# Last stage of a four-layer kernel: six places for gathered planes, two pairs' last products moved into the last attention, normalisation roots in later steps

**Trace summary.** The page is one execution under the profiler, slowest core; times in us unless marked ns, Lnnn a source line. Parts: engine busy times, 40 slices in busy tenths (PEclk is TensorE's granted clock), DMA queues, the critical chain, the costliest instruction groups (busy, mean ns, idle before and its releaser), DMA issues.

```text
span 684.2 us, 8110 instructions
## 1 busy us (share of the span) xinstructions
PE 604.8 (88%) x2616; PEld 240.1 (35%) x2616; DVE 516.2 (75%) x837; ACT 376.6 (55%) x668; POOL 396.4 (58%) x252
## 2 busy tenths in 40 slices
PE   3695888888779997999989999999999799988967
PEld 1332333322263331233434434344444344422322
DVE  6986899999954555788858878787887878838623
ACT  2378689998652250317466584756658346554400
POOL 3453777888702050203977959598795855982131
PEclk9898999999999997999999999999999989988999
DMA  9840000000006553331204021040401201446195
GB/s 333 341 193 0 1 0 0 0 0 0 0 1 160 129 138 85 85 73 27 66 1 92 1 59 34 1 93 1 92 1 39 55 0 62 174 150 223 37 384 223
DMA packets 20803, 57.44 MB, mean 84 GB/s; under 512 B 5144, under 2 KB 5272, under 8 KB 19608
## 3 DMA queue, kind: packets, MB, share of 16 engines
q1 hardware_dynamic: 16880, 42.61, 20.2%
q0 software_dynamic: 2304, 8.79, 3.7%
q10 hardware_dynamic: 1584, 5.59, 3.1%
HBM read 14.62 MB, written 21.57 MB: 53 GB/s over the span
## 4 chain that ended last, share of the span: by engine, by line
PE 58%; DVE 20%; issue 7%; ACT 5%; POOL 4%; DMA 4%; SPq 1%; DVEq 0%; POOLq 0%; ACTq 0%
PE PS L1697 16%; PE PS L1684 10%; PE PS L1662 9%; PE PS L1573 5%; DVE RB L484 3%; DMA R<-planes,IDX 3%; PE PS L1582 2%; PE PS L1800 2%; DVE SM L700 2%; PE PS L1651 2%; PE PS L1716 2%; DVE RB L560 2%; DVE SM L464 2%; DVE RB L567 1%; DVE PS L552 1%
## 5 line engine op out<-in xcount | busy, mean ns | idle before, releaser
L700 DVE TENSOR_REDUCE SM<-PS 128x1 f32<-128x512 f32 x256 | 165.1, 684 | 63.8 <-PE PS L1662 63.4
L1146 ACT ACTIVATE RB<-PS 128x512 f32<-128x512 f32 x256 | 138.8, 594 | 94.1 <-PE PS L1684 92.8
L1379 POOL TENSOR_TENSOR RB<-RB 128x1024 f32<-128x1024 f32 x60 | 141.1, 2371 | 11.9 <-DVE RB L729 10.3
L1684 PE MATMUL PS<-R 98*128 98x512 f32 x256 | 97.4, 461 | 7.5 <-ACT RB L1146 7.5
L1662 PE MATMUL PS<-R 96*128 96x512 f32 x256 | 89.1, 420 | 12.1 <-DVE SM L700 6.0
L1697 PE MATMUL PS<-RB 128*64 128x512 f32 x320 | 88.9, 639 | 0.0
L1684 PEld LDWEIGHTS PS<-R 98*128 98x128 f32 x256 | 39.8, 193 | 93.6 <-ACT RB L1146 53.1
L1500 PE MATMUL PS<-RA,W 128*128 (+1 forms) x128 | 62.8, 635 | 8.8 <-DVE RB L560 5.4
L1662 PEld LDWEIGHTS PS<-R 96*128 96x128 f32 x256 | 48.8, 193 | 48.3 <-DVE SM L700 23.7
L1379 POOL TENSOR_TENSOR EX<-EX,RB 128x1024 f32<-128x1024 f32 x24 | 56.4, 2370 | 7.2 <-ACT RB L1146 6.6
L1697 PE MATMUL PS<-RB,RA 128*64 128x512 f32 x192 | 53.5, 637 | 0.0
(11 more groups left out here) (183 smaller groups left out, 968.3 us busy)
## 6 DMA issues: line engine op xcount, KB each, us to landing
R<-WS SPq DMA_DIRECT2D x72, 128.0 KB, 2.4
planes<-R SPq DMA_DIRECT2D x8, 1089.0 KB
planes<-RA SPq DMA_DIRECT2D x7, 1023.5 KB, 3.9
X<-x SPq DMA_DIRECT2D x8, 512.0 KB, 7.2
RB<-RB SPq DMA_DIRECT2D x32, 128.0 KB, 4.0
RB<-RB ACTq DMA_DIRECT2D x14, 280.5 KB, 4.2
out<-X SPq DMA_DIRECT2D x7, 512.0 KB, 8.7
R<-R SPq DMA_DIRECT2D x20, 128.0 KB, 2.5
```

Of the source, the lines that this page charges most:

```text
L700: v.tensor_reduce(MX[:, par, tile, h:h + 1], bank(2 + h), AX.X, ALU.max)\
L1146: act(slot[:, h * HALF:(h + 1) * HALF], bank(4 + h), ACT.Exp).then_inc(s["p_ready"], 1)
L1379: i = g.tensor_tensor(out, out, PT[j % SLOTS][par], ALU.add)
L1684: mm(bank(4 + h), stack(b, par, 1)[0:98, j * P:(j + 1) * P], stack(b, par, 0)[0:98, h * HALF:(h + 1) * HALF]).then_inc(s["t_mm"], 1)
```

**Timings so far.**

| | before |
|---|---|
| median of 3 runs | 685.36 us (684.53 to 686.55) |
| the profiled execution | 686.06 us, span 684.2 us |
| busy share of the span: PE, DVE, ACT, POOL | 88%, 75%, 55%, 58% |
| PE busy in 400 to 540 us (attentions in their steady course) | 140.0 of 140 us |
| PE busy in 600 to 605, 615 to 625 and 655 to 665 us | 2.44, 7.26 and 5.20 us |
| DMA's mean busy share in 655 to 665 us | 1.00 |
| granted TensorE clock, mean of the span | 0.962 |

**Task.**

```python
x = x + _L2_conv_ref(_gn(x), ...)
x = x + _L3_conv_ref(_gn(x), ...)

def _L2_conv_ref(x, w1, b1, a1, w2, b2, a2, wa, ba, aa):
    ...
    score = jnp.einsum('nci,ncj->nij', e1, e2)        # 1024 x 1024 for each image
    score = jax.nn.softmax(score, axis=2)
    out = jnp.einsum('nij,ncj->nci', score, asm)

def _L3_conv_ref(x, theta_s, w_dw, w_pw):
    ...                                               # each channel shifted by its own (y, x)
    s = z1 * (1 - dy) * (1 - dx) + z2 * (1 - dy) * dx + z3 * dy * (1 - dx) + z4 * dy * dx
    s = s * w_dw[None, :, None, None]
    return jnp.einsum('bchw,oc->bohw', s, w_pw)
```

**Modification.**

- The windows get six places of 2211 columns: five in R and one in RB. Pairs 0 and 4 share a place, and pairs 1 and 5; every other pair has its own. Pairs 6 and 7 use columns of R that are free when the last attention's scores are done.
- `pointwise3` of pairs 0 and 1 comes behind steps 2 and 9 of the last attention, in banks 2 and 3; `add3` of both moves between VectorE's additions of that attention.
- Pairs 0 to 3 are normalised for layer 3 by ScalarE in steps 8, 10, 12 and 14 of the attention of pair 6; before, GpSimd did it between its additions.
- The roots of batches GN3B and GN3C move from steps 1 and 10 of the last attention to steps 4 and 13.
- In the attentions of pairs 0 to 6 a step begins with `rows` of the next pair and not with `scores`. SyncE stores pair 0 before it writes plane 6.

```diff
--- before.py
+++ after.py
@@ -261,18 +261,37 @@
         G3P = RA.rearrange("p a n -> p (a n)")[:, 2 * L:2 * L + HH * ROW]
         G3 = G3P.rearrange("p (y x) -> p y x", x=ROW)[:, :, 0:WW]
         ZEROS = R[:, 0:PAD].bitcast(F32)
-        SLOTS3 = 3
+        SLOT3 = 2 * WIN + ROW
+        PLACES = [2, None, 3, 4, 2, None, 0, 1]
+        KINDS = sorted({m for m in PLACES if m is not None})
+
+        def slot(m):
+
+            return KINDS.index(PLACES[m]) if PLACES[m] is not None else len(KINDS)
+
+        def slot_before(m):
+
+            return max([q for q in range(m) if PLACES[q] == PLACES[m]], default=None)
+
+        def windows(m):
+
+            if PLACES[m] is None:
+                return RB[:, 13 * L:13 * L + SLOT3]
+            return R[:, PLACES[m] * SLOT3:(PLACES[m] + 1) * SLOT3].bitcast(F32)
 
         def window(m, k):
 
-            at = 4 * L + (2 * (m % SLOTS3) + k) * WIN
-            return R[:, at:at + WIN].bitcast(F32)
+            return windows(m)[:, k * WIN:(k + 1) * WIN]
 
         def shifted(m, k, dy, dx):
 
-            at = 4 * L + (2 * (m % SLOTS3) + k) * WIN + dy * ROW + dx
-            flat = R[:, at:at + BANDROWS * ROW].bitcast(F32)
+            at = k * WIN + dy * ROW + dx
+            flat = windows(m)[:, at:at + BANDROWS * ROW]
             return flat.rearrange("p (y x) -> p y x", x=ROW)[:, :, 0:WW]
+
+        def bank3(p):
+
+            return 4 if p % 2 == 0 and p >= 2 else 2
 
         def plane_of(p):
 
@@ -325,7 +344,7 @@
             zeros_set cleared theta_in base_set index_done taps_set pads_set g3_ready plane_in
             pw_mm res_done stored""".split()
         s = {n: ctx.enter_context(nc.semaphore(n)) for n in names}
-        gathered = [ctx.enter_context(nc.semaphore("gathered%d" % k)) for k in range(SLOTS3)]
+        gathered = [ctx.enter_context(nc.semaphore("gathered%d" % k)) for k in range(len(KINDS) + 1)]
         x_in = [ctx.enter_context(nc.semaphore("x_in%d" % p)) for p in range(PAIRS)]
 
         block = ctx.enter_context(nc.Block())
@@ -409,13 +428,22 @@
             stacked(2, 2)
             for q in range(3, PAIRS):
                 stacked(q, q % 3)
-            for p in range(PAIRS - 1):
+            def plane_written(p):
+
                 sp.wait_ge(s["g3_ready"], p + 1)
                 sp.dma_start(plane_of(p)[:, 0:KEPT], G3P[:, 0:KEPT]).then_inc(s["plane_in"], 16)
 
-            for p in range(PAIRS - 1):
+            def stored(p):
+
                 sp.wait_ge(s["res_done"], 2 * p + 2)
                 sp.dma_start(od[:, p, :], X[:, p, :]).then_inc(s["stored"], 16)
+
+            for p in range(PAIRS - 2):
+                plane_written(p)
+            stored(0)
+            plane_written(PAIRS - 2)
+            for p in range(1, PAIRS - 1):
+                stored(p)
             for h in range(2):
                 sp.wait_ge(s["res_done"], 2 * PAIRS - 1 + h)
                 sp.dma_start(half(od, PAIRS - 1, h), half(X, PAIRS - 1, h)).then_inc(s["stored"], 16)
@@ -888,23 +916,35 @@
                 i.then_inc(s["add_dve"], 1)
                 v.wait_ge(s["add_dve"], j - 1)
 
+            def add3(p):
+
+                v.wait_ge(s["pw_mm"], p + 1)
+                for k in range(2):
+                    v.tensor_tensor(half(X, p, k), bank(bank3(p) + k), half(X, p, k), ALU.add)\
+                        .then_inc(s["res_done"], 1)
+
             q = PAIRS - 2
             coefs3(GN3B)
             shift3(GN3B)
             for par in range(2):
                 add_first(PAIRS - 1, 1, par)
             v.wait_ge(s["first_added"], 2 * PAIRS)
-            for h in range(2):
-                scaled(q, h)
-                residual(q, h)
             add(2)
+            scaled(q, 0)
+            residual(q, 0)
+            add3(0)
+            scaled(q, 1)
+            residual(q, 1)
+            add(3)
             end_stats(q, 0)
             link(end_stats(q, 1))
             coefs3(GN3C)
-            add(3)
+            add(4)
             shift3(GN3C)
-            for j in (4, 5, 6, 7):
-                add(j)
+            add(5)
+            add3(1)
+            add(6)
+            add(7)
             q = PAIRS - 1
             for h in range(2):
                 scaled(q, h)
@@ -918,14 +958,7 @@
             v.tensor_scalar(G3, X[:, q, :].rearrange("p (y x) -> p y x", x=WW), SC[:, q:q + 1], SH[:, q:q + 1],
                             ALU.mult, ALU.add).then_inc(s["g3_ready"], 1)
 
-            def add3(p):
-
-                v.wait_ge(s["pw_mm"], p + 1)
-                for k in range(2):
-                    v.tensor_tensor(half(X, p, k), bank(2 + 2 * (p % 2) + k), half(X, p, k), ALU.add)\
-                        .then_inc(s["res_done"], 1)
-
-            for p in range(PAIRS):
+            for p in range(2, PAIRS):
                 add3(p)
 
 
@@ -1223,9 +1256,21 @@
                 link(act(SC[:, lo:hi], VAR[:, lo:hi], ACT.Ln, scale=0.5, bias=EPSC))
                 act(SC[:, lo:hi], SC[:, lo:hi], ACT.Exp, scale=-0.5).then_inc(s["root_done"], 1)
 
-            for p in range(1, PAIRS - 1):
+            def normed3(m):
+
+                if m == 0:
+                    a.wait_ge(s["coef_ready"], GN3A + 1)
+                    a.wait_ge(s["pads_set"], 1)
+                    a.wait_ge(s["index_done"], 1)
+                need(a, s["plane_in"], 16 * m)
+                act(G3, X[:, m, :].rearrange("p (y x) -> p y x", x=WW), ACT.Identity, scale=SC[:, m:m + 1],
+                    bias=SH[:, m:m + 1]).then_inc(s["g3_ready"], 1)
+
+            for p in range(1, PAIRS - 2):
                 attend(p, p % 3, extra={13: lambda: root3(GN3A)} if p == 5 else {})
-            late = {1: lambda: root3(GN3B), 10: lambda: root3(GN3C)}
+            attend(PAIRS - 2, 0, extra={8: lambda: normed3(0), 10: lambda: normed3(1), 12: lambda: normed3(2),
+                                        14: lambda: normed3(3)})
+            late = {4: lambda: root3(GN3B), 13: lambda: root3(GN3C)}
             attend(PAIRS - 1, 1, lead=False, extra=late)
             for h in range(2):
                 product_out(PAIRS - 1, h)
@@ -1362,11 +1407,15 @@
             def gather(m):
 
                 g.wait_ge(s["plane_in"], 16 * (m + 1))
-                need(g, s["pw_mm"], m + 1 - SLOTS3)
+                if m == 0:
+                    g.wait_ge(s["index_done"], 1)
+                    g.wait_ge(s["t_mm"], 32 * (PAIRS - 2))
+                if slot_before(m) is not None:
+                    g.wait_ge(s["pw_mm"], slot_before(m) + 1)
                 for k in range(2):
                     g.indirect_dma_start(window(m, k), None, planes[m],
                                          bass.IndirectOffsetOnAxis(IDX[:, k:k + 1].bitcast(mybir.dt.uint32), 0))\
-                        .then_inc(gathered[m % SLOTS3], 16)
+                        .then_inc(gathered[slot(m)], 16)
 
             def sums(p, between={}):
 
@@ -1415,23 +1464,23 @@
                 if p < PAIRS - 2:
                     sums(p)
                 elif p == PAIRS - 2:
-                    g.wait_ge(s["coef_ready"], GN3A + 1)
-                    g.wait_ge(s["index_done"], 1)
-                    g.wait_ge(s["t_mm"], 32 * p)
-                    sums(p, {2: lambda: normed3(0), 3: lambda: normed3(1), 4: lambda: normed3(2),
-                             5: lambda: normed3(3), 6: lambda: gather(0)})
-
-
+                    sums(p, {6: lambda: gather(0)})
+
+            g.wait_ge(s["pv_done"], 2 * CHUNKS * (PAIRS - 2))
+            gather(1)
+            g.wait_ge(s["t_mm"], 32 * (PAIRS - 1))
+            gather(2)
+            gather(3)
             g.wait_ge(s["coef_ready"], GN3B + 1)
             normed3(4)
-            g.wait_ge(s["t_mm"], 32 * (PAIRS - 1))
-            gather(1)
-            gather(2)
             normed3(5)
+            gather(4)
             g.wait_ge(s["coef_ready"], GN3C + 1)
             normed3(6)
-            for m in range(3, PAIRS):
-                gather(m)
+            gather(5)
+            g.wait_ge(s["t_mm"], 32 * PAIRS)
+            gather(6)
+            gather(7)
 
 
         @block.tensor
@@ -1721,16 +1770,41 @@
 
                 products(p, b, CHUNKS - 2 + n // 2, n % 2)
 
-            def attend(p, b, lead=True, lag=True, first=False):
+            def pointwise3(p):
+
+                t.wait_ge(gathered[slot(p)], 32 if slot_before(p) is None else 64)
+                if p == 0:
+                    t.wait_ge(s["taps_set"], 4)
+                    t.wait_ge(s["s_read"], 32 * PAIRS)
+                elif p == 1:
+                    t.wait_ge(s["res_done"], 2)
+                elif p == 2:
+                    t.wait_ge(s["p_ready"], 32 * PAIRS)
+                else:
+                    t.wait_ge(s["res_done"], 2 * p - 2)
+                for tap in range(4):
+                    dy, dx = divmod(tap, 2)
+                    for k in range(2):
+                        for src in range(2):
+                            image = src ^ k
```

(38 more changed lines are left out.)

**Effect.** Faster: a run takes 2.6% less time than it did.

The changed kernel takes 668.53 us, the median of four runs (665.80 to 671.05), against 685.17 us for the kernel before; the ratio is 0.974, with a 95% interval of 0.971 to 0.977. That is 17 us, about 2.5%. A second set of runs gave 669.39 us against 686.38 us, ratio 0.975 (0.972 to 0.977). The profiled execution took 671.05 us, with a span of 669.2 us.

A forecast was written before the change was run, and what follows sets the result against it. The prediction took places for gathers as the end's bound: last plane at about 650 us, four pairs until 666.1 (other path 667), 3.9 us to the end, span 670.5, time 671.7, plus 1.3 for normalisations: 673 us, 666 to 681.

The forecast's parts named there:

- The end is bound by places: At the end, gathers sat 27.0 us behind pointwise matmuls; with six places, seven gathers no longer stand behind the last plane.
- The last attention ends where it did: Last attention: ends near 642 us, losing ScalarE's statistics waits but taking in 7.29 us of matmuls and other waits.
- up to 11.3 us: ScalarE's waits for statistics that the last attention loses, with one of them outside it.
- The wait for pair 0's gather: At step 2 of the last attention: a new wait of 2 to 3 us.
- Moving the products: Products of pairs 0 and 1 go into the last attention: 7.29 us of matmuls leave the end.
- Two paths that end together: At the end: TensorE's four pairs from about 651.5 until 666.1 us; the last plane's write, gather and products until 667.
- A wrong sign inside the sum: ScalarE's four normalisations in the attention before the last, each waiting for the previous plane: 1.3 us added.
- Rows ahead of scores are worth nothing: Order inside a step of the attentions: worth nothing where PE is already busy throughout.

**Why the prediction was right.**

The prediction was 673 us, 666 to 681; the kernel takes 668.5 us, 17 us less than before. The main cause is that TensorE, which bounds the last part of the kernel, stands less and no longer runs at the lower granted clock. From GpSimd's first addition for pair 6 to the end of the span took 112.4 us before and 96.9 us after. In these, with nearly the same matmuls, TensorE was idle for 17.3 us before and 7.7 after, and busy for 95.1 us before and 89.2 after. Two sorts of stops went:

- Stops for the last gathers. Before, they stood behind matmuls and landed in a crowd: TensorE stood 5.4 us for them (4.80 and 0.58), and its next 32 matmuls took 5.2 us instead of 3.8. In the changed kernel all gathers but the last pair's have left by 642 us, and TensorE stands for none of them after the last attention. The last plane is written when it was (649.6 us, 650.1 before).
- Stops inside the last attention, when ScalarE waited for statistics. With the later roots alone the kernel was 8 us faster and this attention's stretch 8.8 us shorter: 3.6 us of idle time and 5.2 us of matmuls that had run slower.

The steps of the prediction, one by one:

- **"The end is bound by places": right as the state of the kernel before, but only about a third of the gain hangs on it alone.** The prediction took the gathers' waits for a free place as what bounds the end. With three places put back into the changed kernel it took 674.7 us, 5 to 6 us more. Six places with neither the later roots nor the moved products gave 675.8 us, 10 us less than before; this kernel also kept the normalisations on ScalarE and the rows first, and of its gain only 4.3 us lie behind the last softmax sums. The parts do not add up. Later roots alone, in the kernel before, gave 8 us (678.2 against 685.8); with the roots put back early in the changed kernel it took 668.1 us, no more: ScalarE waited 5.3 us again, but TensorE had pair 1's products to do meanwhile.
- **"The last attention ends where it did": right, but its terms had other sizes than given.** The prediction let the waits that leave the attention cancel with the products that enter it, and did not work out that sum. The end of its sums came at 641.8 us (642.3 before), and from GpSimd's first addition for pair 6 it is 69.5 us instead of 70.5. With late roots alone that stretch was 61.7 us, so ScalarE's waits had cost 8.8 us there. The prediction gave "up to 11.3 us", of which 4.7 us lie outside; the two waits inside are 6.6 us. They cost more than their length, because matmuls ran slower after each stop, which the prediction had not counted. The moved products then put 7.2 us back: without them the changed kernel's stretch was 62.3 us. That is the 7.29 us that the prediction read off the rows. The wait for pair 0's gather was 1.10 us and not 2 to 3. That the two sides cancel within 1 us is in part luck.
- **Moving the products: worth less than it looks.** The prediction counted them as leaving the end. They took 9.2 us from the stretch at the end and gave 7.2 us to the attention. With all products at the end but six places the kernel took 670.5 us, 2 to 3 us more, and the intervals overlap. The work of TensorE only changed its place. The part left over goes with fewer gathers at the end: with all products there, the last one took 13 to 14 us to land, and TensorE stood 1.5 us for gathers.
- **"Two paths that end together": right, and this is why nothing more was found.** The prediction had TensorE's path end at 666 us of the span and the last plane's at 667; TensorE's last matmul ended at 665.3, and the last gather landed 1 us before TensorE came to it (660.7, and 661.7 us). With pair 0's gather earlier the kernel took 669.1 us, and TensorE then stood 0.97 us for the last gather. When TensorE was given free banks and VectorE a shorter queue, the kernel took 671.0 us, with TensorE waiting 2.95 us for the last gather; with pair 0's gather earlier as well, 668.3 us, with a wait of 3.18 us. Beside them the changed kernel as it is took 669.4 us.
- **A wrong sign inside the sum: the normalisations on ScalarE.** The prediction added 1.3 us for their waits. The waits are there (3.8 us in three), but with the four normalisations back on GpSimd the kernel took 674.8 us, 6 us more. They free GpSimd, so that pair 0's gather leaves 3.5 us earlier, counted from its first addition; TensorE stood 1.10 us for it at step 2 and not 5.39, and its 32 matmuls took 3.77 us and not 5.20. The prediction had a wait of 2 to 3 us there and did not see that these normalisations set it.
- **"Rows ahead of scores are worth nothing": right.** Alone it gave 684.5 us (ratio 0.998, 0.996 to 1.001); taken out of the changed kernel, 669.6.

How the 673 us compare: the profiled execution took 671.05 us, 2 us less. Of these, 1.3 us are that added term and 1.3 us the span (669.2 us and not 670.5), of which 0.8 us are the end of TensorE's last matmul. Against them stands 0.7 us that the prediction left out between span and time: it added 1.2 us, the median before less the span of the profiled execution, where this execution itself took 1.9 us more than its span, before and after. The other 2.5 us, to 668.5, are that the profiled execution was the slowest of the four: it had a mean granted clock of 0.969, the other three 0.976 to 0.979 and 665.8 to 669.1 us. Its clock was 1.00 from 560 to 665 us, so what was lower lies ahead of the last two attentions.

**What to carry to other kernels.**

Work moved out of the end into a stretch that the same engine bounds comes back there nearly in full (9.2 us out, 7.2 us in); what pays is that the engine stands less, here because transfers start before the crowd and because it has work while another engine waits. Several cures of one wait do not add up, so each should be timed alone and also taken out of the whole: the later roots were worth 8 us and 0 us. A stop of the bounding engine can cost more than its length: 6.6 us of waits were worth 8.8 us. Before shortening the bounding path at an end, compute the next one: here the last plane's way through memory was about 1 us shorter than TensorE's, and three attempts on the engines gave nothing.

**What the runs showed of the hardware.**

A stop of TensorE could cost more than its length. In the kernel before, after stops of several us in the last attention, the granted clock was down: its stretches, core 0 (us from the start: length, busy time of each engine, then the granted clock, the DMA share and GB/s):

```profile
600.00:605.00 5.00, 2.44 (x6) 0.87 (x6) 1.24 (x7) 2.67 (x6) 4.36 (x4) 0.66 0.44 141
...
625.00:635.00 10.00, 9.33 (x24) 2.87 (x24) 8.65 (x9) 5.00 (x11) 3.17 (x1) 0.66 0.26 106
```

In its chain four products that take 1.01 us elsewhere took 1.91 us there:

```profile
603.75 1.91 PE PS L1697 x4
...
609.32 1.01 PE PS L1697 x4
```

The changed kernel's granted clock is 1.00 in every stretch from 590 to 665 us. The Trainium skill, page "TensorE: Matmul & The Clock Gate", section "What's actually happening", says that the array's clock is gated to half after idleness and released by activity; the two durations, 1.91 and 1.01 us, agree with 1.2 and 2.4 GHz. Stops ahead of layer 3's products showed it too: with the normalisations back on GpSimd the first 32 matmuls took 5.20 us after a stop of 5.39 us, and with free banks and VectorE's shorter queue the last 32 took 5.41 us after one of 2.95 us; without a stop they took 3.77 us. A stop does not always do it: after one of 3.18 us, with pair 0's gather earlier as well, the last 32 matmuls took 3.77 us, at a granted clock of 1.00.

A gather's time to land varied with how many were in flight beside it: 4.3 to 11.9 us in the kernel before, 5.6 and 5.7 us for the last pair in the changed kernel, where no other pair's gather was left, and 13.99 us where four pairs' gathers were issued within 13 us of each other beside the stores. DMA's mean busy share was 0.91 to 0.98 around both the 5.7 us and the 11.9 us, so the share alone does not tell them apart; no run separates the number of gathers from the stores beside them.
